# Adjacency tables from edge blocks: the first and third block of a window share one slot, and GpSimd weights three of six one-hots in one tensor product

**Profiler page.** How to read it: one execution, slowest core, us unless ns; L and a number is a source line. 1 busy time by engine, 2 the same in 40 slices (tenths; PEclk the granted TensorE clock), 3 DMA queues, 4 the chain that set the end, 5 groups by cost and what they waited for, 6 DMA issues and landing times.

```text
span 2203.3 us, 30580 instructions
## 1 busy us (share of the span) xinstructions
PE 2134.1 (97%) x10662; PEld 1874.0 (85%) x10662; DVE 1544.1 (70%) x2664; ACT 1083.6 (49%) x2032; POOL 592.1 (27%) x1036
## 2 busy tenths in 40 slices
PE   8999985899999999999999999999999999999999
PEld 8999964597688888888888888888888888888888
DVE  8964575464876677777777776677777777776665
ACT  6952352453644454445554544454445555544453
POOL 4500001111133322223332233322223332233320
PEclk9999985999999999999999999999999999999999
DMA  2002022510111111111111111111111111111111
GB/s 66 2 10 68 1 87 84 160 33 30 34 48 39 44 39 39 39 62 39 39 39 44 48 48 44 39 39 39 46 56 39 39 44 39 48 53 39 39 39 57
DMA packets 71022, 101.35 MB, mean 46 GB/s; under 512 B 5847, under 2 KB 41255, under 8 KB 70871
## 3 DMA queue, kind: packets, MB, share of 16 engines
q1 hardware_dynamic: 67523, 93.70, 13.6%
q0 software_dynamic: 3040, 5.19, 0.8%
q10 hardware_dynamic: 308, 0.51, 0.1%
HBM read 91.63 MB, written 7.74 MB: 45 GB/s over the span
## 4 chain that ended last, share of the span: by engine, by line
PE 76%; DVE 0%; issue 0%; ACT 0%
PE psum L690 25%; PE psum L691 25%; PE psum L692 25%; PE psum L2345 1%; PE psum L2236 0%; PE psum L2226 0%; ACT w_forms_hi L2077 0%; ACT f_rows L684 0%; DVE x_rows L2525 0%; DVE stats L653 0%; PE psum L2243 0%; DVE norm_shift L646 0%; DVE x_rows L2492 0%; DVE hidden L2409 0%; ACT w_forms_hi L2075 0%
## 5 line engine op out<-in xcount | busy, mean ns | idle before, releaser
L690 PE MATMUL psum<-w_hi,hidden_hi 128*125 128x512 f32 x1280 | 503.9, 394 | 2.4 <-issue 2.4
L692 PE MATMUL psum<-w_hi,hidden_lo 128*125 128x512 f32 x1280 | 505.2, 395 | 0.0
L691 PE MATMUL psum<-w_lo,hidden_hi 128*125 128x512 f32 x1280 | 505.0, 395 | 0.0
L691 PE MATMUL psum<-x_forms_lo,w_forms_hi 128*128 128x418 f32 x1260 | 445.4, 353 | 0.0
L2492 DVE SCALAR_TENSOR_TENSOR x_rows<-psum,leaf_by_token,x_rows 125x512 f32<-125x512 f32 x320 | 234.0, 748 | 255.2 <-PE psum L692 255.2
L2018 POOL TENSOR_TENSOR w_forms<-w_raw 128x128 f32<-128x128 f32 x189 | 104.8, 583 | 1121.8 <-PE psum L692 579.5
L2116 ACT ACTIVATE hidden<-psum 128x418 f32<-128x418 f32 x315 | 162.0, 514 | 488.1 <-PE psum L692 485.9
L690 PEld LDWEIGHTS psum<-w_hi,hidden_hi 128*125 128x125 f32 x1280 | 237.8, 186 | 58.8 <-issue 2.7
L692 PEld LDWEIGHTS psum<-w_hi,hidden_lo 128*125 128x125 f32 x1280 | 237.1, 185 | 59.1
L691 PEld LDWEIGHTS psum<-w_lo,hidden_hi 128*125 128x125 f32 x1280 | 237.5, 186 | 54.4
L2465 DVE TENSOR_TENSOR hidden_lo<-hidden,hidden_hi 128x418 fp32r<-128x418 f32 (+1 forms) x384 | 255.2, 691 | 21.2 <-ACT hidden_hi L2138 21.2
(11 more groups left out here) (381 smaller groups left out, 3438.8 us busy)
## 6 DMA issues: line engine op xcount, KB each, us to landing
w_raw<-in_w SPq DMA_DIRECT2D x127, 512.0 KB, 3.7
expert_raw<-in_experts SPq DMA_DIRECT2D x8, 1024.0 KB, 5.8
expert_results_d<-expert_results SPq DMA_DIRECT2D x16, 160.0 KB, 4.8
c_rows_d<-c_rows SPq DMA_DIRECT2D x10, 250.0 KB
x_rows<-in_x SPq DMA_DIRECT2D x5, 448.0 KB
W_raw<-in_gnn_W SPq DMA_DIRECT2D x4, 512.0 KB, 4.4
W_raw<-in_gnn_W SPq DMA_DIRECT2D x1, 2048.0 KB, 9.4
b_by_token<-in_b SPq DMA_DIRECT2D x8, 256.0 KB, 3.8
```

The costliest lines, as they stand in the source:

```text
L690: t.matmul(out, stat[0], mov[0], start=start, stop=False, skip_group_check=again)
L691: t.matmul(out, stat[0], mov[1], start=False, stop=False, skip_group_check=again)
L692: return t.matmul(out, stat[1], mov[0], start=False, stop=stop, skip_group_check=again)
```

**Timings so far.**

- time, median of 3: 2203.53 us
- profiled execution, span: 2203.3 us
- PE busy: 2134.1 us (97%)
- PEld busy: 1874.0 us (85%)
- DVE busy: 1544.1 us (70%)
- ACT busy: 1083.6 us (49%)
- POOL busy: 592.1 us (27%)

**Reference program.**

```python
edge_index = jnp.stack([src, dst])
x = x + _L0_gnn_ref(_layernorm(x), edge_index, ...)   # agg = segment_sum(x[src], dst); two matmuls with batch norm
x = x + _L0_ffn_ref(_layernorm(x)[None], ...)[0]      # 8 experts, sinkhorn gates, top-k routing
x = x + _L1_gnn_ref(_layernorm(x), edge_weight, ...)  # agg = segment_sum(x[col] * vals[:, None], row); agg @ weight.T
x = x + _L1_ffn_ref(_layernorm(x)[None], ...)[0]      # tree of 8 leaves, gelu between two matmuls per leaf
```

**Change tried.** Three blocks are picked for each window (`PICKS`): first, third, second. The second keeps a slot of its own. The first slot takes, row by row, the edge of the first block if it lies in the window, and else that of the third. Only where a row has both in the window does a loop run (once, for that third block, and inside it the blocks past the third). Its count comes from a product of ones with the overlaps and is read after set 0; closing of a set moves behind the products of the next one, and ScalarE's drain one set further. ScalarE copies the table of all blocks. GpSimd weights three of the six low one-hots of a set in one tensor product, with the weights spread along the row; ScalarE three instead of four.

```diff
+PICKS = (0, 2, 1)
...
-    c[:, C_COL:C_LOW] = np.arange(COLUMNS)
+    c[:, C_COL:C_LOW] = np.arange(1, COLUMNS + 1)
     c[:, C_LOW:C_BLKNO] = np.arange(128) - 16 * TR
-    c[:, C_W2K:C_SEL] = KEY * np.arange(1, NW + 1)
-    c[:, C_SEL:C_Q] = (2 * p[:, None, None] + np.arange(2)[:, None] - np.arange(SLOTS)).reshape(128, 2 * SLOTS)
+    c[:, C_W2K:C_SEL] = KEY * np.arange(1, NW + 1) - 1
+    c[:, C_SEL:C_Q] = (2 * p[:, None, None] + np.arange(2)[:, None] - np.array(PICKS)).reshape(128, 2 * len(PICKS))
...
-    HERE = 2
+    HERE = 3
...
-            s.then(v.tensor_reduce(most[:, :], g.psum[0:1, ROWS, NW:2 * NW].rearrange("o (g j) -> o g j", j=SET),
-                                   X, ALU.max))
-            at.counted = s.then(v.tensor_single_scalar(g.extra[:, :], most[:, :], 0.0, ALU.max))
+            s.then(v.tensor_single_scalar(beyond[:, :], g.psum[0:1, ROWS, NW:2 * NW], 0.0, ALU.max))
+            s.then(v.tensor_reduce(most[:, 0], beyond[:, :].rearrange("o (g j) -> o g j", j=SET), X, ALU.max))
+            s.mark(v.tensor_copy(g.rest[:, :], most[:, 0]))
+
+            v.wait_ge(turned, KEY_PICKED)
+            s.then(v.tensor_tensor(place[:, :, :], picked(PICK_KEY, slice(0, 2)),
+                                   g.w2k[0:EB, :].unsqueeze(1).to_broadcast([EB, 2, NW]), ALU.subtract))
+            s.then(v.scalar_tensor_tensor(out=inside[:, :, :], in0=place[:, :, :], scalar=float(COLUMNS + 1),
+                                          in1=place[:, :, :], op0=ALU.is_lt, op1=ALU.mult))
+            s.then(v.scalar_tensor_tensor(out=third_key[:, :], in0=inside[:, 0, :], scalar=0.0,
+                                          in1=inside[:, 1, :], op0=ALU.is_le, op1=ALU.mult))
+            s.mark(v.tensor_tensor(g.pair_key[:, :, 0], inside[:, 0, :], third_key[:, :], ALU.max))
+            at.first_in = s.mark(v.tensor_single_scalar(first_in[:, :], inside[:, 0, :], 0.0, ALU.is_gt))
+            at.keys = s.mark(v.tensor_tensor(g.pair_key[:, :, 1], picked(PICK_KEY)[:, 2, :], g.w2k[0:EB, :],
+                                             ALU.subtract))
+
+            def columns_of(n):
+                windows = slice(n * SET, (n + 1) * SET)
+                shape = [EB, SET_PAIRS, COLUMNS]
+                v.tensor_tensor(E[:, n % RING], g.columns[0:EB, :].unsqueeze(1).to_broadcast(shape),
+                                g.pair_key[:, windows, :].rearrange("p w u -> p (w u)").unsqueeze(2).to_broadcast(shape),
+                                ALU.is_equal).then_inc(column_made, 1)
+
+            def lows_of(n):
+                windows = slice(n * SET, (n + 1) * SET)
+                shape = [EB, SET_PAIRS, 128]
+                v.tensor_tensor(L[:, n % RING], g.lows[0:EB, :].unsqueeze(1).to_broadcast(shape),
+                                g.pair_low[:, windows, :].rearrange("p w u -> p (w u)").unsqueeze(2).to_broadcast(shape),
+                                ALU.is_equal).then_inc(low_made, 1)
+
+            def blend(a, to):
+
+                first, third = two[:, a, 0, :], two[:, a, 1, :]
+                s.mark(v.tensor_tensor(first_part[:, a], first, first_in[:, :], ALU.mult))
+                s.then(v.scalar_tensor_tensor(out=third_part[:, a], in0=first_in[:, :], scalar=0.0, in1=third,
+                                              op0=ALU.is_equal, op1=ALU.mult))
+                return s.mark(v.tensor_tensor(to, first_part[:, a], third_part[:, a], ALU.add))
...
+            def more_made_of(n, low_at, key_at, shift):
+                v.wait_ge(more_used, v.snap(m))
+                for j in range(SET):
+                    v.tensor_scalar(L_more[:, j, :], g.lows[0:EB, :], low_at(j), None, ALU.is_equal)
+                    ins = v.tensor_scalar(E_more[:, j, :], g.columns[0:EB, :], shift(j), key_at(j), ALU.add,
+                                          ALU.is_equal)
+                ins.then_inc(more_made, 1)
+                v.reg_add(m, m, 1)
+
+            def more(n):
+                with v.Fori(0, extra[n % LOAD]):
+                    more_made_of(n, lambda j: late_low[:, n * SET + j:n * SET + j + 1],
+                                 lambda j: late_key[:, n * SET + j:n * SET + j + 1], lambda j: 0.0)
+                    blocks = load_rest(v, rest, n)
+                    lo = load_first(v, first, n)
+                    with v.Fori(0, blocks) as k:
+                        more_made_of(n, lambda j: g.by_block[:, 1, bass.ds(lo[j] + k + len(PICKS), 1)],
+                                     lambda j: g.by_block[:, 0, bass.ds(lo[j] + k + len(PICKS), 1)],
+                                     lambda j: float(KEY * (n * SET + j + 1) - 1))
...
+            s.wait(at.keys)
+            columns_of(0)
+            v.wait_ge(pair_copied, LOW_COPIED)
+            at.lows = blend(0, g.pair_low[:, :, 0])
+            s.wait(at.lows)
+            lows_of(0)
+            v.wait_ge(pair_copied, WEIGHT_COPIED)
+            at.weights = blend(1, g.pair_w[:, :, 0])
+            at.overlap = s.mark(v.scalar_tensor_tensor(out=overlap[:, :], in0=inside[:, 1, :], scalar=0.0,
+                                                       in1=first_in[:, :], op0=ALU.is_gt, op1=ALU.mult))
+            s.mark(v.tensor_tensor(late_low[:, :], two[:, 0, 1, :], first_in[:, :], ALU.mult))
+            at.late = s.mark(v.tensor_copy(late_key[:, :], place[:, 1, :]))
             for n in range(NSETS):
-                pairs = pairs_of(n)
-                windows = slice(n * SET, n * SET + pairs // SLOTS)
-                if n == 0:
-                    v.wait_ge(pair_copied, LOW_COPIED)
-                if n >= RING:
-                    v.wait_ge(used, n - RING + 1)
-                shape = [EB, pairs, 128]
-                v.tensor_tensor(L[:, n % RING, 0:pairs], g.lows[0:EB, :].unsqueeze(1).to_broadcast(shape),
-                                g.pair_low[:, windows, :].rearrange("p w u -> p (w u)").unsqueeze(2).to_broadcast(shape),
-                                ALU.is_equal).then_inc(low_made, 1)
-                if n == 0:
-                    v.wait_ge(turned, KEY_PICKED)
-                    s.then(v.tensor_tensor(g.pair_key[:, :, :].rearrange("p w u -> p u w"),
-                                           picked(PICK_KEY).rearrange("p (u w) -> p u w", u=SLOTS),
-                                           g.w2k[0:EB, :].unsqueeze(1).to_broadcast([EB, SLOTS, NW]), ALU.subtract))
-                if n % LOAD == 0 and n:
-                    extra = load_extra(v, regs[n // LOAD % 2], n)
-                shape = [EB, pairs, COLUMNS]
-                v.tensor_tensor(E[:, n % RING, 0:pairs], g.columns[0:EB, :].unsqueeze(1).to_broadcast(shape),
-                                g.pair_key[:, windows, :].rearrange("p w u -> p (w u)").unsqueeze(2).to_broadcast(shape),
-                                ALU.is_equal).then_inc(column_made, 1)
-                v.reg_mov(need, m)
-                with v.Fori(0, extra[n % LOAD]) as k:
-                    lo = load_first(v, first, n)
-                    v.wait_ge(more_used, v.snap(need))
-                    for j in range(pairs // SLOTS):
-                        b = lo[j] + k
-                        v.tensor_scalar(L_more[:, n % 2, j, :], g.lows[0:EB, :],
-                                        g.by_block[:, 1, bass.ds(b + SLOTS, 1)], None, ALU.is_equal)
-                        ins = v.tensor_scalar(E_more[:, n % 2, j, :], g.columns[0:EB, :],
-                                              float(KEY * (n * SET + j + 1)),
-                                              g.by_block[:, 0, bass.ds(b + SLOTS, 1)], ALU.add, ALU.is_equal)
-                    ins.then_inc(more_made, 1)
-                    v.reg_add(m, m, 1)
-                    v.reg_add(need, m, 1)
+                if n:
+                    if n >= RING:
+                        v.wait_ge(used, n - RING + 1)
+                    lows_of(n)
+                    if n > 1 and (n - 1) % LOAD == 0:
+                        extra = load_extra(v, regs[(n - 1) // LOAD % 2], n - 1)
+                    columns_of(n)
+                    if n == 1:
+                        v.wait_ge(turned, OVERLAPS)
+                        s.then(v.tensor_tensor(beyond[:, :], beyond[:, :], g.psum[0:1, PICK_WEIGHT, OVER_AT:OVER_AT + NW],
+                                               ALU.add))
+                        s.then(v.tensor_reduce(most[:, 1], beyond[:, :].rearrange("o (g j) -> o g j", j=SET), X, ALU.max))
+                        at.counted = s.then(v.tensor_single_scalar(g.extra[:, :], most[:, 1], 1.0, ALU.min))
...
-            for to, of in ((PICK_LOW, rows[1]), (PICK_KEY, rows[0]), (PICK_WEIGHT, rows[2])):
+            for to, of in ((PICK_KEY, rows[0]), (PICK_LOW, rows[1]), (PICK_WEIGHT, rows[2])):
...
+            def finish(n):
+                with t.Fori(0, extra[n % LOAD]):
+                    more_used_of(n)
+                    blocks = load_rest(t, rest, n)
+                    with t.Fori(0, blocks):
+                        more_used_of(n)
```

(226 more changed lines are left out.)

**Forecast.** The prediction took TensorE to bound the stage that builds the adjacency tables. It summed 25 us saved, less 2 us at the start and 1 us in the last sets, to 22 us: 2181.5 us, range 2175 to 2190.

**Effect.** Change in run time: +8.7%.

The kernel got slower: 2396.34 us (median of four runs, 2390.66 to 2397.22) against 2203.07 us for the kernel before, a ratio of 1.0868 with a 95% interval of 1.0853 to 1.0884. The forecast was 2181.5 us.

What follows compares the result with a forecast made beforehand.

Steps and rivals of the forecast that it cites:

- The step that failed: Table stage: TensorE loses the extra block's 0.95 us a set, plus some 0.05 us of closing product, in 25 sets: 25 us.
- the one way to slower that it named: GpSimd's product at 3.6 us a set paces 30 sets at 108 us, about 2213 us; slower by over 0.2%: chance 0.03.
- GpSimd's product: Table stage: one GpSimd tensor product of 384 elements replaces two tensor-scalar operations of 1.01 us each; about 1.75 us expected.
- five sets with an overlap: Table stage: an estimated five of 30 sets hold a window whose first and third block share a row.
- The bound and the removal: Table stage: TensorE sets the pace, 2.0 to 2.8 us a set after the change; 25 sets lose 1.0 us each.
- The start: Before the first weighted products: picks of 270 columns instead of 180, several short operations and two blends; 2 us longer.
- The last sets: Sets without work on x: TensorE needs about 2.0 us, ScalarE or GpSimd nearly the same; 1 us is lost.

**Why the prediction was wrong.**

**The cause.** The forecast was 2181.5 us and the kernel took 2396.3 us because the two new loops run their bodies once in every set even when their counts are zero. With nothing changed but a branch around each loop that skips it at zero, the kernel took 2187.04 us, 0.9923 of the kernel before (interval 0.9906 to 0.994), and the third-block pass showed 9 low one-hots of VectorE instead of 90. That is 209.3 us for 57 needless passes, 60 that ran less the 3 that had work (a pass is one run of a loop's body: VectorE makes one-hots, ScalarE weights them, TensorE adds their products).

**The step that failed** is the one by which TensorE loses the extra block, 0.95 us, in every set whose first and third block share no row. It took a count of zero for no work, and no rival in the prediction had the loops running at zero: the one way to slower that it named was GpSimd's product. Nothing in the trace of before could show the opposite: there the loop ran exactly once in all 30 sets, and its count was one in all of them, since every set has a window of three blocks and none of four. A loop that runs at least once and one that tests first give the same trace on such data. The change was the first to give these loops counts of zero, and no line of the diff tests a count ahead of a body. The reading of the data was close: I estimated five sets with an overlap, and there are three.

**Why a needless pass cost 3.7 us and not the 0.95 us of TensorE's work.** Before, one pass a set had two buffers. After, two passes in series share one, and each goes through VectorE, ScalarE and TensorE before VectorE may build the next. With only the inner loop skipped the kernel took 2243.05 us: the first pass of a set (third block) costs 2.0 us and the second (blocks past the third), on top of it, 5.1 us. With all 60 passes kept and two buffers in place of one it took 2262.31 us, and the stage was 134.8 us shorter. Part of that is the clock: TensorE was granted 0.74 of full in the stage, with 83.8 us of idle time before the products of the passes, and 1.00 with two buffers, where that idle time was 12.2 us. The 0.74 is a mean of two levels: after 2.66 us of idle time the six weighted products of a pass took 1.70 us, with 0.50 granted (1.2 GHz), where the six ahead of that gap took 0.93 us. So one buffer cost time twice, by the waits and by the slower products behind them: with two buffers TensorE was idle 70 us less in the stage and busy 64.8 us less.

**The bound and the removal.** That TensorE sets the pace of the stage while there is work on x, and that a set gets about 1 us shorter, was right, as the kernel with both loops skipped shows: TensorE is busy for all of 40 to 60 us, and its sets with work on x start their products at 44.79, 47.16, 49.94 and 52.31 us, 2.5 us a set on average (forecast 2.0 to 2.8), against 3.4 to 3.8 us before. Its stage ends 19.0 us earlier (forecast 22 us), and the medians differ by 2203.5 - 2187.0 = 16.5 us.

**The start.** I put 2 us on it; with both loops skipped the first weighted product begins at 19.17 us instead of 16.80, 2.4 us later.

**GpSimd's product.** The forecast of about 1.75 us was close to the mean of 1.46 us after and 1.53 us with the loops skipped, but by luck: I took it for work, and over half of it is a wait for VectorE (last section). The strongest way to slower that the prediction named, GpSimd setting the pace with 3.6 us for its product, did not come. With GpSimd back at two tensor-scalar operations and the loops skipped the kernel took 2190.24 us, so the new split is worth about 3 us.

**The last sets** were undersized. The forecast was 2.0 us a set for TensorE and 1 us lost in all; with both loops skipped the last eight sets took 2.44 us each on average, and TensorE stood idle for some 3 us in them. The bound in most of them is not TensorE but VectorE and GpSimd taking turns, which the last section shows. The hand-over to the next stage had no term in the forecast: TensorE waits 2.4 us there, against 0.9 us before the change. With the loops skipped as I thought they were, 2187.0 us would have lain in the range of 2175 to 2190.

**What to carry to other kernels.**

Before pricing a loop whose count comes from data, ask what it does at a count of zero, and look whether the trace at hand ever had one; a kernel whose counts were never below one says nothing on it. Put a branch around a loop that may have nothing to do: here it turned a ratio of 1.087 into 0.992. And a rare path that is sized for rarity (one buffer, a chain through three engines) gets dear as soon as it runs each time: 3.7 us for each needless pass, and with a second buffer 1.3 us (the stage was 176.7 - 102.9 = 73.8 us longer for the same 57).

**What was not expected of the hardware.**

VectorE's one-hots, which read two tiles each, and GpSimd's product exclude each other. Timeline of the kernel with both loops skipped, last sets:

```profile
87.39 1.02 DVE L420 TENSOR_TENSOR column_onehot<-edge_consts,pair_key 125x840 f32<-125x840 f32 x1
87.54 1.55 POOL L652 TENSOR_TENSOR low_weighted<-low_onehot,pair_weight 125x384 f32<-125x384 f32 x1 [0.90 <-DVE low_onehot L427]
...
88.33 1.57 DVE L427 TENSOR_TENSOR low_onehot<-edge_consts,pair_low 125x768 f32<-125x768 f32 x1
...
89.83 1.02 DVE L420 TENSOR_TENSOR column_onehot<-edge_consts,pair_key 125x840 f32<-125x840 f32 x1
```

GpSimd's product (87.54 to 89.09 us) starts inside the column one-hots, and the low one-hots that start inside it take 1.57 us, where the same operation takes 0.93 to 0.96 us with GpSimd idle. Over all 30 sets their mean is 1.27 us, against 0.93 us before the change. The product itself took 0.87 us in the first set, when only a short VectorE operation of two inputs was under way at its start:

```profile
18.58 0.25 DVE L475 TENSOR_TENSOR third_block_low<-first_and_third,first_is_inside 125x90 f32<-125x90 f32 x1
...
18.64 0.87 POOL L652 TENSOR_TENSOR low_weighted<-low_onehot,pair_weight 125x384 f32<-125x384 f32 x1 [18.20 <-DVE pair_weight L437]
18.74 0.83 DVE L476 COPY third_block_key<-place_in_window 125x90 f32<-125x90 f32 x1
```

There the small copy beside it took 0.83 us, about as long as the product. Both products end 0.68 us after the VectorE operation under way at their start: 19.51 - 18.83 us here, and 89.09 - 88.41 us above. So my estimate is 0.68 us for the product alone, and a wait of 0.87 us inside the 1.55 us. A set is then 1.02 us of column one-hots, 0.68 us of product and 0.81 us for the rest of the low one-hots (89.09 to 89.90 us), 2.5 us less what VectorE's operations overlap at their borders; the measured period is 89.83 - 87.39 = 2.44 us. In the sets with work on x the column one-hots follow one another just as closely (44.55, 47.00, 49.44 and 51.89 us), so there TensorE's 2.5 us a set lay only just above this bound. I had priced the product by its own duration alone. That this wait is the cause of the 2.44 us is read from the traces; no run here took it away.

The kernel before could have told it: GpSimd's two operations took 1.26 us together in the first set, where the column one-hots ended 0.18 us after their start, and 2.07 us in the second, where they ended 0.85 us after it.

The Trainium skill states the rule in "SBUF — State Buffer", section "Who interferes with whom": a VectorE instruction with two SBUF inputs contends with a GpSimd instruction that reads SBUF, and the later one blocks until the first is done. By that rule, the trace agrees: the low one-hots' 0.93 us becomes 1.57 us when GpSimd's product is under way, and the product's 0.68 us becomes 1.55 us behind the column one-hots.
